# An attention and gated-FFN block on eight cores: the projection stage with x loaded transposed and tokens on partitions

## The diff under test

x comes transposed (channels on partitions) from the host, for the keys (`xt`) and for the own queries (`xq`). The mean is taken out by centring the weights: TensorE multiplies each weight by I - 1/C. The variance comes from a centred x (the same matrix), squared by ScalarE and summed by a product with a column of 1/C. Projections use x itself as the stationary operand, so their results have tokens on partitions. 1/std is multiplied into a small rotation table per token on GpSimd (keys), into V by the scale of its copies, and into Q on VectorE. K and Q are turned after the rotation, K onto its rotated bias, which a product of 12 rows lays into the bank. The low part of K moves from GpSimd to VectorE. `pack` and the biases are loaded through ScalarE's queue; the own x for the residual comes late. What stood between the first ring entries (V of chunks 3 and 4, Q of groups 2 and 3) moves ahead of them. `ORDER`, with one short unit first and three last, is the same before and after.

```diff
 # SyncE: loads
-            load_x(1) ... load_tables(c) for four chunks (cos and sin, 256 KB each), pack in two parts
+            load_x(1)
+            sp.dma_start(xq[:, :], xq_in).then_inc(x_loaded[0], 16)
+            load_x(2)
...
 # TensorE
+            def center_x(k):
+                pe.wait_ge(x_loaded[k], 16)
+                if k > 1:
+                    pe.wait_ge(var_done, place[k - 1] + 1)
+                nc.tensor.matmul(PS[:, center_bank(k), 0:CHUNKS[k][1] * P], const("center"), x,
+                                 start=True, stop=True).then_inc(x_centered, 1)
+            def sum_squares(k):
+                pe.wait_ge(squared, place[k] + 1)
+                for j in range(n):
+                    last = nc.tensor.matmul(PS[:, center_bank(k), j:j + 1], square[:, t + j, :], share[:, :],
+                                            start=True, stop=True)
+            def k_bias(k):
+                    pe.wait_ge(k_low, k - 1)
+                nc.tensor.matmul(PS[:, KT_BANK, :], bias[:, 0:C], bias[:, C + (k - 1) * CH:C + k * CH],
+                                 start=True, stop=False)
+            def k_transpose(k):
+                pe.wait_ge(k_summed, k)
+                for j in range(TPC):
+                    last = nc.tensor.matmul(PS[:, KT_BANK, j * P:(j + 1) * P], K1[:, at:at + P], ident,
+                                            start=False, stop=(j == TPC - 1))
-            warm_up(13)
+            warm_up(8)
...
+            sum_squares(3)
+            q_to_quads(0)
+            k_bias(2)
+            k_transpose(2)
+            center_x(4)
+            k_project(4)
+            sum_squares(4)
+            q_to_quads(1)
+            v_project(2)
+            v_project(3)
+            k_bias(3)
+            k_transpose(3)
+            v_project(4)
+            k_bias(4)
+            k_transpose(4)
             def ring_entry(e):
                 if n == 0:
-                    pe.wait_ge(q_set, HG)
+                    pe.wait_ge(q_set, 2 * HG)
...
-            between = {2: (q_to_quads, 1), 3: (v_project, 3), 4: (v_project, 4)}
 # ScalarE
             def v_copy(k):
-                nc.scalar.activation(V[:, tiles, :, 0:D], ...)       # one of 128x512
+                act.wait_ge(rstd_done, place[k] + 1)
+                for j in range(n):                                   # four of 128x128
+                    last = nc.scalar.activation(V[:, (k - 1) * TPC + j, :, 0:D],
+                                                PS[:, V_BANKS[k], j * C:(j + 1) * C].rearrange("p (h d) -> p h d", d=D),
+                                                ACT.Copy, scale=rstd[:, t + j:t + j + 1])
...
+            nc.scalar.activation(Qhigh[:, :], PS[:, Q_BANK, 0:ROWS], ACT.Copy).then_inc(q_high, 1)
+            q_set_groups(0)
+            k_high_part(2)
+            square_x(4)
+            q_set_groups(1)
+            v_copy(2)
+            v_copy(3)
             k_high_part(3)
+            v_copy(4)
             k_high_part(4)
 # GpSimd
+            def x_table(k):
+                pool.wait_ge(rstd_done, place[k] + 1)
+                nc.gpsimd.tensor_tensor(turn[:, t:t + n, :], table.rearrange("p (t f) -> p t f", t=n),
+                                        rstd[:, t:t + n].unsqueeze(2).broadcast_to([P, n, TABLE]),
+                                        ALU.mult).then_inc(turn_done, 1)
 # VectorE
+            def k_low_part(k):
+                dve.wait_ge(k_high, k)
+                nc.vector.tensor_tensor(Klow[:, cols], PS[:, KT_BANK, :], Khigh[:, cols].bitcast(f32),
+                                        ALU.subtract).then_inc(k_low, 1)
+            x_var(1)
             k_turn(1)
+            x_var(0)
             k_sum(1)
+            x_var(2)
+            q_turn()
             k_turn(2)
             k_sum(2)
+            k_low_part(1)
             dve.wait_ge(q_high, 1)
+            nc.vector.tensor_tensor(Qlow[:, :], PS[:, Q_BANK, 0:ROWS], Qhigh[:, :].bitcast(f32),
+                                    ALU.subtract).then_inc(q_low, 1)
+            x_var(3)
             k_turn(3)
+            k_low_part(2)
             k_sum(3)
+            x_var(4)
             k_turn(4)
             k_sum(4)
+            k_low_part(3)
+            k_low_part(4)
```

More of the change, by code:

```diff
@@ L38 @@
 PAIRS = [(0, 0), (1, 0), (0, 1)]
+HALF = D // 2
+TABLE = 2 * D
+BIAS_ROWS = 3 * HALF
 PACK = {}
 _at = 0
-for _name, _n in (("ident", P), ("wk", 2 * C), ("bk", 2), ("wq", 2 * C), ("wv", C), ("bq", 2), ("head_rows", HG),
-                  ("cosq", ROWS), ("sinq", ROWS),
-                  ("bv", 1), ("scales", 4 * FT)):
+for _name, _n in (("center", C), ("wk", C), ("wv", C), ("wq", C), ("table", KT * TABLE), ("tableq", OWN * TABLE),
+                  ("bq", C), ("ident", P), ("head_rows", HG), ("bv", 1), ("scales", 4 * FT)):
     PACK[_name] = slice(_at, _at + _n)
@@ L259, in block_kernel @@
         early = ctx.enter_context(ExitStack())
[L260 to L263, removed]
+        xt = sb("xt", [P, T], f32, early)
+        xq = sb("xq", [P, ROWS], f32, early)
+        bias = sb("bias", [BIAS_ROWS, C + T], f32, early)
+        square = sb("square", [P, TILES, P], f32, early)
+        turn = sb("turn", [P, TILES, TABLE], f32, early)
         K1 = sb("K1", [P, T], f32, early)
-        K2 = sb("K2", [P, T], f32, early)
+        K2 = sb("K2", [P, 2, CH], f32, early)
+        Q0 = sb("Q0", [P, ROWS], f32, early)
         Q1 = sb("Q1", [P, ROWS], f32, early)
@@ L293, in block_kernel, with center_bank @@
         CHUNKS = [(0, OWN)] + [(OWN + TPC * c, TPC) for c in range(NCH)]
-        LN_ORDER = [1, 2, 0] + list(range(3, NCH + 1))
+        LN_ORDER = [1, 0, 2, 3, 4]
         place = {k: n for n, k in enumerate(LN_ORDER)}
[L297 to L306, removed]
+        CENTER_BANK, Q_CENTER_BANK, Q_BANK, KT_BANK = 6, 5, 3, 7
+        SPREAD_BANKS = (3, 0)
+        K_BANKS, V_BANKS = (None, 0, 1, 4, 5), (None, 2, 3, 4, 5)
+        def center_bank(k):
+            return CENTER_BANK if k else Q_CENTER_BANK
         x_loaded = [sem(f"x_loaded{k}") for k in range(len(CHUNKS))]
-        key_pack_loaded, pack_loaded, mask_loaded = sem("key_pack_loaded"), sem("pack_loaded"), sem("mask_loaded")
-        cos_loaded, sin_loaded = ([sem(f"{n}_loaded{i}") for i in range(NCH)] for n in ("cos", "sin"))
+        pack_loaded = [sem(f"pack_loaded{n}") for n in range(len(LOADS))]
+        bias_loaded, mask_loaded, own_loaded = sem("bias_loaded"), sem("mask_loaded"), sem("own_loaded")
         tail_loaded = sem("tail_loaded")
@@ L343, in _ @@
         def _(sp):
-            x_tiles = x_in.rearrange("(t p) f -> p t f", p=P)
             def load_x(k):
[L346 to L354, removed]
+                cols = slice((k - 1) * CH, k * CH)
+                sp.dma_start(xt[:, cols], xt_in[:, cols]).then_inc(x_loaded[k], 16)
             load_x(1)
-            sp.dma_start(pack[:, 0:KEYS_PACKED], pack_in[:, 0:KEYS_PACKED]).then_inc(key_pack_loaded, 16)
+            sp.dma_start(xq[:, :], xq_in).then_inc(x_loaded[0], 16)
             load_x(2)
-            load_x(0)
-            load_tables(0)
-            sp.dma_start(pack[:, KEYS_PACKED:], pack_in[:, KEYS_PACKED:]).then_inc(pack_loaded, 16)
             load_x(3)
             load_x(4)
-            for c in range(1, NCH):
-                load_tables(c)
             sp.dma_start(maskb[:, :], maskb_in).then_inc(mask_loaded, 16)
@@ L414, in _, with center_keys @@
             ident, identb = const("ident"), maskb[:, MKEYS + HG * STEP:]
[L416 to L422 removed]
+            def center_keys():
+                pe.wait_ge(pack_loaded[0], 16)
+                nc.tensor.matmul(PS[:, KT_BANK, 0:C], const("center"), const("wk"),
+                                 start=True, stop=True).then_inc(w_centered, 1)
@@ L427, in q_project @@
             def q_project():
[L428 to L432, removed]
-                last.then_inc(q_proj, 1)
-            def q_to_quads(n):
[L437 to L443, removed]
+                pe.wait_ge(wvq_copied, 1)
@@ new lines, in q_project, with q_transpose @@
+                for j in range(OWN):
+                    last = nc.tensor.matmul(PS[:, Q_BANK, j * C:(j + 1) * C], xq[:, j * P:(j + 1) * P], wc[:, 2, :],
+                                            start=True, stop=True)
+                last.then_inc(q_proj, 1)
+            def q_transpose():
+                pe.wait_ge(pack_loaded[3], 16)
+                pe.wait_ge(q_summed, 1)
+                for j in range(OWN):
+                    last = nc.tensor.matmul(PS[:, Q_BANK, j * P:(j + 1) * P], Q0[:, j * C:(j + 1) * C], ident,
+                                            start=True, stop=True)
+                last.then_inc(q_transposed, 1)
@@ L451, in k_project @@
                 t, n = CHUNKS[k]
[L452 to L458, removed]
+                pe.wait_ge(wk_copied, 1)
+                pe.wait_ge(x_loaded[k], 16)
+                if k == 4:
+                    pe.wait_ge(var_done, place[0] + 1)
```

(116 more changed lines are left out.)

194 lines of the change are left out of this document (85 added, 109 removed).

## The computation

```python
# x: (1, 2048, 128), 16 heads of 8, float32
def attn(x):                                   # x already layer-normed
    q = x @ Wq.T + bq;  k = x @ Wk.T + bk;  v = x @ Wv.T + bv     # split in heads
    q = q * cos + rotate_half(q) * sin         # rotation by position
    k = k * cos + rotate_half(k) * sin
    scores = q k^T / sqrt(8) + causal mask
    return softmax(scores) v @ Wo.T + bo
def ffn(x):                                    # ternary weights, 128 -> 512 -> 512 -> 512 -> 128
    h = silu(lin(x, w1)) * lin(x, w2)
    h = gelu(lin(h, h1));  h = gelu(lin(h, h2))
    return lin(h, w3)
x = x + layernorm(attn(layernorm(x)))
x = x + layernorm(ffn(layernorm(x)))
```

## The kernel as it stood

| | before |
|---|---|
| median of the timed runs | 147.15 us |
| the profiled execution's own time | 142.65 us |
| its span, first to last instruction, slowest core | 140.9 us |
| spans of the 8 cores | 138.6 to 140.9 us |
| granted TensorE clock, 0 to 17 us / 17 to 32 us / 32 to 118 us | 0.80 / 0.89 / 1.00 |
| busy share PE / DVE / ACT / POOL | 86% / 62% / 51% / 35% |

### One profiled run, no edit

How to read it: one execution, slowest core, us unless ns; L and a number is a source line. 1 busy time by engine, 2 the same in 40 slices (tenths; PEclk the granted TensorE clock), 3 DMA queues, 4 the chain that set the end, 5 groups by cost and what they waited for, 6 DMA issues and landing times.

```text
span 140.9 us, 3395 instructions; the slowest of 8 cores (138.6 to 140.9 us)
## 1 busy us (share of the span) xinstructions
PE 120.5 (86%) x1333; PEld 84.9 (60%) x1333; DVE 87.5 (62%) x191; ACT 71.7 (51%) x167; POOL 50.0 (35%) x48
## 2 busy tenths in 40 slices
PE   6818786699779699999999999999999785999940
PEld 2213343378556465856776677576877543999940
DVE  5481797847779878768768867765633444624023
ACT  3223278469452187267358638825666510758310
POOL 8832324235700009999999930000002011000010
PEclk9985799779999999999999999999999999999997
DMA  4999942213799479900000000000000000000001
GB/s 115 207 208 254 240 131 57 56 26 71 175 215 209 95 204 324 326 9 0 5 0 5 2 5 0 0 5 2 5 0 5 0 5 2 0 0 0 5 0 37
DMA packets 7714, 10.58 MB, mean 75 GB/s; under 512 B 849, under 2 KB 4434, under 8 KB 7698
## 3 DMA queue, kind: packets, MB, share of 16 engines
q1 hardware_dynamic: 7698, 10.36, 29.0%
HBM read 7.07 MB, written 0.13 MB: 51 GB/s over the span
## 4 chain that ended last, share of the span: by engine, by line
PE 54%; issue 16%; DVE 15%; DMA 8%; SPq 3%; ACT 1%; POOL 1%; POOLq 1%; DVEq 0%; ACTq 0%
PE PS L565 14%; PE PS L518 13%; PE PS L582 12%; DMA X<-in_x 8%; DVE mpart L965 5%; PE PS L530 3%; PE PS L521 3%; PE PS L457 2%; PE PS L569 2%; PE PS L466 2%; SPq L347 1%; PE PS L535 1%; DVE QB L973 1%; DVE K L871 1%; DVE K L875 1%
## 5 line engine op out<-in xcount | busy, mean ns | idle before, releaser
L722 ACT ACTIVATE PR<-PS 128x512 f32<-128x512 f32 (+3 forms) x96 | 40.5, 477 | 32.2 <-PE PS L569 25.7
L965 DVE TENSOR_REDUCE mpart<-PS 128x1 f32<-128x1024 f32 (+3 forms) x32 | 31.6, 1021 | 6.9 <-PE PS L518 6.6
L565 PE MATMUL PS<-QB,KP 128*128 128x512 f32 (+3 forms) x96 | 31.9, 394 | 0.0
L518 PE MATMUL PS<-KP,QB 128*128 128x512 f32 (+1 forms) x80 | 26.3, 409 | 1.4 <-DVE mpart L965 0.8
L819 POOL TENSOR_TENSOR rstd<-var,nhalf 128x1 f32<-128x1 f32 (+1 forms) x5 | 2.9, 587 | 52.2 <-DVE var L924 52.2
L582 PE MATMUL PS<-PR,V 128*9 128x128 f32 (+7 forms) x768 | 20.9, 242 | 0.3 <-ACT PR L722 0.3
L565 PEld LDWEIGHTS PS<-QB,KP 128*128 128x128 f32 x96 | 18.0, 198 | 1.3
L582 PEld LDWEIGHTS PS<-PR,V 128*9 128x9 f32 x768 | 14.7, 90 | 3.9 <-ACT PR L722 1.7
L518 PEld LDWEIGHTS PS<-KP,QB 128*128 128x128 f32 x80 | 13.4, 190 | 5.7 <-DVE mpart L965 1.6
L965 DVE TENSOR_REDUCE mx<-PS 128x1 fp32r<-128x256 f32 (+3 forms) x16 | 13.0, 823 | 4.4 <-PE PS L521 4.2
L569 PE MATMUL PS<-maskb 128*128 128x64 bf16 x64 | 12.8, 203 | 0.0
(11 more groups left out here) (110 smaller groups left out, 176.6 us busy)
## 6 DMA issues: line engine op xcount, KB each, us to landing
h<-in_h SPq DMA_DIRECT2D x2, 1024.0 KB, 10.1
KP<-Khigh SPq DMA_DIRECT2D x12, 128.0 KB, 2.4
X<-in_x SPq DMA_DIRECT2D x4, 256.0 KB, 7.7
cos<-in_cos SPq DMA_DIRECT2D x4, 256.0 KB, 9.0
sin<-in_sin SPq DMA_DIRECT2D x4, 256.0 KB, 8.9
KP<-Klow SPq DMA_DIRECT2D x6, 128.0 KB, 2.5
KP<-Khigh SPq DMA_DIRECT2D x8, 64.0 KB, 2.0
w<-in_w SPq DMA_DIRECT2D x1, 512.0 KB, 5.4
```

What stands on the lines that cost most here:

```text
L518: last = nc.tensor.matmul(tile[:, at:at + width], queries, KP[:, g, k0 + at:k0 + at + width], start=True, stop=not diagonal)
L565: last = nc.tensor.matmul(out, KP[:, g, kt * P:(kt + 1) * P], QB[:, g, b:b + blocks, :, :].rearrange("p b h i -> p (b h i)"), start=True, ...
L722: nc.scalar.activation(PR[:, s % PRING, :, q0:P].rearrange("p h (b i) -> p b h i", i=STEP), PS[:, SBANK + s % SRING, 0:blocks * HG * STEP] ...
L965: nc.vector.tensor_reduce(dst, tile[:, 0:keys], AX.X, ALU.max).then_inc(ring_used, 1)
```

## A guess before measuring

The chain ahead of the first maximum, with ScalarE as limit, was to bound the change: VectorE free near 36.2 us against about 32, less about 1 us back and 1 us for an overlong sum, net +2: 149.2 us, range 144.3 to 153.0.

## Timing with the edit

Run time went up by 6.8%.

The changed kernel takes 154.08 us (median of 11 runs, 153.49 to 155.55), the kernel before 146.17 us in the same rounds (143.11 to 148.13, 10 runs). The ratio is 1.068 (95% interval 1.061 to 1.075): 6.8% slower, where 149.2 us was forecast.

What follows compares the result with a forecast made beforehand.

Steps and rivals of the forecast that it cites:

- What bounds the kernel there: Ahead of the first product for a maximum (TensorE, 31.84 us): gain or loss there passes to the end through dense attention.
- Transfers no longer bind: At the start, where the first 17 us waited for x: 2 MB of cos and sin go, so transfers stop limiting.
- Q's low part ends near 19 us, 6 to 7 us earlier: Ahead of the first maximum: with transfers no longer binding, Q is whole near 19 us instead of 25.8.
- its sum of the beginning: The forecast's added-up times for the kernel's beginning, which it said may be 1 us too long.
- ScalarE becomes the limit, VectorE free near 36.2 us: Before the first maxima: ScalarE's ordered work from 20.3 to 32.5 us, then K's last chain; VectorE free about 32 before.
- About 1 us comes back, as V and Q no longer stand between the first maxima: At the first maxima: V of chunks 3 and 4 and Q's second half are gone from between them, a gain.
- The strongest way to the other side: Before the maxima: shorter V and head copies, VectorE alone sets the start, free near 30.5 us; 144.5 us, no own chance.

## Review

### Why the prediction was wrong

The prediction forecast 149.2 us, 2 us slower; the kernel became 8 us slower, 154.08 against 146.17 us (6.8%). The main cause is TensorE's added work ahead of the first product for a maximum: on a typical core it is busy 29.7 us of the 31 from 8 to 39 us, where it was busy 16.4 of 23. Even on core 1, which has its first weights early (6.2 us) and runs its first products at full speed, it is busy 26.2 us of 28.3, and the first maximum starts at 36.3 us, 5.1 later than the typical core before. An engine so full cannot catch up a late start: on six cores the first weights landed at 6.9 to 8.3 us and the first products ran slow (1.5 to 1.9 us for a group that takes 1.05), and they start their maxima at 39.5 to 41.5 us.

Taking TensorE work away (no centring of x, bf16 squares: 2.9 us; no bias products for K: 3.7 us) moved the typical start of the first maximum by 6.6 us of the 9.0 that the change cost, with first weights landing no earlier. Arranging K ahead of V between these two steps moved it 1.1 us more and took 1.4 us out of the attention behind it. With all of it together TensorE is busy 18.3 us of 24.4, the kernel took 146.1 us beside 147.5 us of the kernel before, and started its maxima at 32.4 us against 31.2. By the span of the typical core (the median over all cores of several executions, 140.5 us before and 150.8 after), which rests on more executions than the starts, leaving out the centring gives 3.2 us, leaving out the bias products 2.3 and the order of K and V 3.5, of 10.3; so the work on TensorE is the largest part, and the order of K and V, with the clock behind it, a real one.

- **What bounds the kernel there.** The prediction said that a gain or loss ahead of the first maximum passes to the end. Right: the start moved 9.0 us and the typical core's span 10.3 us; of the profiled cores' difference 1.4 us more came in the attention and 0.6 behind it.
- **Transfers no longer bind.** Right for the later chunks of x, and wrong for the beginning. The first product with weights now starts at 5.9 to 8.3 us, as 2 queues load side by side. The Trainium skill, in "DMA: Bandwidth & Descriptors", section "Queues, rings and completion order", says that each transfer engine takes the queues in turns, packet by packet; a start of 4.7 to 6.3 us with the other loads held back agrees. Holding them back gained nothing on the median, since other loads then came late (the next weights at 10.5 us on one core). What this costs was not isolated, but the cores show that it is not small: with the loads held back and K ahead of V, the three cores that waited for no later load started their maxima at 32.8 to 37.3 us, the five that did at 39.0 to 42.7.
- **Q's low part ends near 19 us, 6 to 7 us earlier.** This is the step that failed. It ends at 23.7 us (median) against 25.5 before, so 1.8 us earlier, and 4.7 later than forecast; the first maximum, forecast at 36.2 us, starts at 40.2, so the whole of those 4 us is there already at Q's low part. The prediction took 1 us off because its sum of the beginning might be too long; it was too short. The sum followed transfers, VectorE, GpSimd and ScalarE and let TensorE's products fit in between; apart from 1.7 us for the last bias and turns it had no term for TensorE, which got centring products, sums of squares, K's bias and the turning of K, 19.7 us, some 12 more than fell away, and is the engine that all others wait for. It could have been counted from the diff: per chunk a centring, four sums and a bias, each about 1 us, for one projection less. On the two cores with early weights and full speed the low part ends at 20.7 and 21.0 us, on the others at 22.0 to 25.9; with the centring left out it starts 2.4 us earlier on the median although the weights land as late. So the products and the late, slow beginning share the miss, and the runs do not part them.
- **ScalarE becomes the limit, VectorE free near 36.2 us.** The stretch from Q's low part to the first maximum was forecast at 17.2 us and measured 16.4 (23.7 to 40.2), and the order at its end is as forecast: heads, V copies, K's high part, low part, bias, turning. ScalarE's sizes were right too (0.69 us for a head copy, 0.42 for a V copy). But in the slowest core's chain ScalarE holds only 5 us of it, and TensorE nearly all of the 8 us before and 2.7 behind, so that the length came out near is in part luck.
- **About 1 us comes back, as V and Q no longer stand between the first maxima.** Wrong in sign. Those products stood there in idle time. Made ahead in the kernel before, with nothing else changed, they cost 2.2% (1.4 to 3.1%): they add 2.3 us to the chain ahead of the first maximum, and the attention stretch gets 1.8 us longer. In that stretch the granted clock falls to 0.5, the 1.2 GHz level, for 3.4 to 10.2 us on every core; on the two cores whose TensorE was read line by line that is about 1 us after it idled 1.56 us in one piece. The Trainium skill, in "TensorE: Matmul & The Clock Gate", section "What's actually happening", says that the clock follows how busy the engine has been; the trace agrees, and filling the idle times with products of zeros in the changed kernel brought the clock back to 1.00 up to 50 us on all eight cores (6.8 to 14.8 us of half clock without them) and the attention stretch from 80.7 to 78.7 us.
- **The strongest way to the other side** (copies run shorter, VectorE alone sets the start, 144.5 us) did not come: VectorE was not near its limit, 12.6 us busy in 31.

What stays open: 1.4 us of the typical core (141.9 against 140.5) even with K ahead of V and both the centring and the bias left out; how the cost of late first weights and slow first products divides; and what the half clock of 22 to 27 us costs on the cores that have it. Leaving out the centring also takes one product out of the way to the variance, so not all of its 3 us need be TensorE's load.

### What to carry to other kernels

Before work is moved from VectorE and ScalarE to TensorE, add up TensorE's busy time in that stage, counted by instructions of the trace, and put it beside the stage's length: an engine with 7 us to spare cannot take 13 more. Products between two waits can be filler, not load, where another engine sets the pace; moving them ahead then costs their time there (2.3 us here) and the clock behind (1.8 us). Look at each core for the start of the stage behind the change and for the landing of its first weights: the slowest core's chain (first weights at 5.9 us) hides what six other cores lose at the beginning.

### What the runs showed of the hardware

- A product of a 128x128 float32 stationary tile with a single column costs nearly as much as with 128 columns: on the slowest core four sums take 0.95 us and four projections 1.05.
- A float32 product of 12 rows and 512 columns took 1.12 us, no less than one of 128 rows (1.02 us for centring a chunk).
- VectorE read halves of 4 columns, in place or exchanged, from PSUM and a small table repeated for every head at 689 and 681 ns for 128x512, no slower than a plain add of that size (690 ns).
- The low part of K on VectorE took 690 ns where GpSimd took 1270.
- TensorE's first products behind an idle time of 2.0 to 3.4 us took 1.5 to 1.9 us for a group that takes 1.05 later, on three of six cores with 1.00 in the profile's clock column. Behind 1.0 and 1.5 us of idle time they took 1.05 us there, but 1.9 us on one core behind 1.2 us with K ahead of V.
